# Weight maxima and scales placed elsewhere on VectorE, first steps reordered, high part first in the down projection

## The edit

In the first step VectorE normalises the first rows before it takes the low part of the key weights, and GpSimd waits for those rows before its own low part. The aggregates of the third part of the rows move from the end of step 0 into step 1. The maxima of the weight blocks and their scales move to other places in steps 2 to 6, with a new place, "output", between the low part of outT and that of kT. The relative scales (scale times inverse row maximum) are computed on GpSimd instead of VectorE. The rounding of the last |h| tile is halved between VectorE and ScalarE. In the down projection the passes on the high part of o come first and wait for that part alone; those on the low part follow and wait for it. Ahead of it, 12 filler matmuls replace 20.

```diff
-BUSY_UP, BUSY_GATED, BUSY_PRODUCT, BUSY_TILE, BUSY_DOWN = 10, 8, 52, 9, 20
+BUSY_UP, BUSY_GATED, BUSY_PRODUCT, BUSY_TILE, BUSY_DOWN = 10, 8, 52, 9, 12
...
             pool.wait_ge(s["wk_lo"], 1)
+            pool.wait_ge(s["xn_ready"], 1)
             low_of("wkv_hi", 2, wkv_sb, wkv, slice(D, 2 * D), "wv_lo")
...
+            def relative_scales(ms, a, n, part):
+
+                pool.wait_ge(s["w_scaled"], 1 + ms.start // 2)
+                scl, rel = (blk[:, k, ms, :].rearrange("p m (a n) -> p (m a) n", n=n) for k in (1, 3))
+                pool.tensor_tensor(rel, scl, inv_rows[:, part].unsqueeze(2).to_broadcast([P, a, n]), ALU.mult).then_inc(s["w_relative"], 1)
+
...
             def weight_high(m):
 
-                pool.wait_ge(s["w_scaled"], 1 + m // 2)
+                pool.wait_ge(s["w_relative"], 1 + m // 2)
...
                 if u == 4:
+                    relative_scales(slice(0, 2), 2 * FT, GB, slice(0, 2 * FT))
                     weight_product(0)
                     weight_product(1)
...
             pool.wait_ge(s["xq16_done"], 2)
+            relative_scales(slice(2, 3), CT, DB, slice(2 * FT, 2 * FT + CT))
             weight_product(2)
...
-            def silu_abs(ft):
-
-                act.activation(hq_of[ft], g_sb[:, ft, :], ACT.Identity, scale=FH).then_inc(s["hq_done"], 1)
+            def silu_abs(ft, cols=slice(0, N)):
+
+                act.activation(hq_of[ft][:, cols], g_sb[:, ft, cols], ACT.Identity, scale=FH).then_inc(s["hq_done"], 1)
...
             silu_abs(4)
+            act.wait_ge(s["o_done"], 1)
+            silu_abs(FT - 1, slice(HALF, N))
...
             def down(c):
                 if c:
-                    pe.wait_ge(s["ol_done"], c + 1)
+                    pe.wait_ge(s["oh_done"], c + 1)
...
                 for tt in range(TT):
                     if c == 0:
+                        pe.wait_ge(s["oh_first"], tt + 1)
+                    cols = slice(c * OC + tt * P, c * OC + (tt + 1) * P)
+                    passes(y_ps[c % 4][:, tt, :], [(o16[0][:, ft, cols], wdT[e][:, ft, :]) for ft in range(FT) for e in range(2)], stop=False)
+                    if c == 0:
                         pe.wait_ge(s["ol_first"], tt + 1)
-                    cols = slice(c * OC + tt * P, c * OC + (tt + 1) * P)
-                    passes(y_ps[c % 4][:, tt, :], [(o16[a][:, ft, cols], wdT[e][:, ft, :])
-                                                   for ft in range(FT) for a, e in PASSES]).then_inc(s["down_ready"], 1)
+                    elif tt == 0:
+                        pe.wait_ge(s["ol_done"], c + 1)
+                    passes(y_ps[c % 4][:, tt, :], [(o16[1][:, ft, cols], wdT[0][:, ft, :]) for ft in range(FT)], start=False) \
+                        .then_inc(s["down_ready"], 1)
...
                 if attend:
                     low_part(outT, pv_ps, "outT", u - 1)
+                place_for("output")
                 if project:
                     low_part(kT, slot[1], "kT", u + 1)
...
                 then(dve.tensor_reduce(rows[:, part], by_row(scl), AX.X, ALU.max))
-                then(dve.reciprocal(inv_rows[:, part], rows[:, part]))
-                dve.tensor_tensor(by_row(rel), by_row(scl), inv_rows[:, part].unsqueeze(2).to_broadcast([P, a, n]), ALU.mult) \
-                    .then_inc(s["w_scaled"], 1)
+                dve.reciprocal(inv_rows[:, part], rows[:, part]).then_inc(s["w_scaled"], 1)
...
             stats_of(0)
-            low("wkv", wkv_sb, wkv, "wk_lo")
-            step(0, 0, True, False, False, {"inputs": (lambda: low("wq", wq_sb, wq, "wq_lo"), lambda: stats_of(1)), "queries": (lambda: stats_of(2),)})
-            step(1, 1, True, True, False, {"queries": (lambda: stats_of(3),)})
+            step(0, 0, True, False, False, {"norm": (lambda: low("wkv", wkv_sb, wkv, "wk_lo"),),
+                                            "inputs": (lambda: low("wq", wq_sb, wq, "wq_lo"), lambda: stats_of(1)),
+                                            "queries": (lambda: then(load_stats(2)),)})
+            step(1, 1, True, True, False, {"inputs": (lambda: row_stats(2),), "queries": (lambda: stats_of(3),)})
             dve.wait_ge(s["tanh_done"], 1)
-            step(2, 0, True, True, True, {"end": (lambda: weight_max(0, 0), lambda: weight_max(0, 1))}, normalise=False)
-            step(3, 1, True, True, True, {"sums": (lambda: weight_max(1, 0),), "end": (lambda: weight_max(1, 1),)})
-            step(4, 0, True, True, True, {"sums": (input_scales,), "end": (lambda: weight_max(2, 0),)})
-            step(5, 1, True, True, True, {"sums": (lambda: weight_max(2, 1),)})
-            step(6, 0, True, True, True, {"sums": (down_scales,)})
+            step(2, 0, True, True, True, {"output": (lambda: weight_max(0, 0),), "end": (lambda: weight_max(0, 1), lambda: weight_max(1, 0))},
+                 normalise=False)
+            step(3, 1, True, True, True, {"output": (lambda: weight_max(1, 1),), "end": (input_scales,)})
+            step(4, 0, True, True, True, {"output": (lambda: weight_max(2, 0),), "end": (lambda: weight_max(2, 1),)})
+            step(5, 1, True, True, True, {"end": (down_scales,)})
+            step(6, 0, True, True, True)
...
-            def silu_int(ft):
-                then(dve.tensor_scalar(hq_of[ft], g_sb[:, ft, :], FH, None, ALU.mult))
+            def silu_int(ft, cols=slice(0, N)):
+                then(dve.tensor_scalar(hq_of[ft][:, cols], g_sb[:, ft, cols], FH, None, ALU.mult))
...
                     dve.wait_ge(s["o_done"], 1)
-                    silu_int(5)
-                if 0 < ft < FT - 1:
+                    silu_int(FT - 1, slice(0, HALF))
+                if ft:
                     dve.wait_ge(s["hq_done"], ft)
```

More of the change, by code:

```diff
@@ L198, in build @@
             stats2_done aggr2_done var2_done rstd2_done minus2_done minus_done shift2_done aggr_done xn2_done xmax_done
-            w_max_done w_scaled w_prod w_int_done w_rounded w_rel w16_hi w16_lo wT_ready wTA_done diag_done rowd_ready rowd_done dve_step
+            w_max_done w_scaled w_relative w_prod w_int_done w_rounded w_rel w16_hi w16_lo wT_ready wTA_done diag_done rowd_ready rowd_done dve_step
             xq_int xq_hi xq16_done xqt_ready xqtA_done xqtD_done
@@ L668, in keep_busy, with passes @@
                     pe.matmul(bank[4], ident16[:, :], wdT[0][:, 0:TT, :].rearrange("p f n -> p (f n)"), start=True, stop=True)
-            def passes(dst, pairs, start=True):
+            def passes(dst, pairs, start=True, stop=True):
                 for n, (w, r) in enumerate(pairs):
-                    mm = pe.matmul(dst, w, r, start=start and n == 0, stop=n == len(pairs) - 1)
+                    mm = pe.matmul(dst, w, r, start=start and n == 0, stop=stop and n == len(pairs) - 1)
                 return mm
@@ L1115, in weight_max, with weight_scales @@
                 dve.tensor_reduce(blk[:, 0, m, ns], w_nat[:, m, ns, :], AX.X, ALU.max, apply_absolute_value=True).then_inc(s["w_max_done"], 1)
-            def weight_scales(ms, a, n, part):
-                am, scl, inv, rel = (blk[:, k, ms, :] for k in range(4))
+            def weight_scales(ms, n, part):
+                am, scl, inv = (blk[:, k, ms, :] for k in range(3))
                 by_row = lambda v: v.rearrange("p m (a n) -> p (m a) n", n=n)
@@ L1124, in weight_scales @@
                 then(dve.tensor_reduce(rows[:, part], by_row(scl), AX.X, ALU.max))
-                then(dve.reciprocal(inv_rows[:, part], rows[:, part]))
-                dve.tensor_tensor(by_row(rel), by_row(scl), inv_rows[:, part].unsqueeze(2).to_broadcast([P, a, n]), ALU.mult) \
-                    .then_inc(s["w_scaled"], 1)
+                dve.reciprocal(inv_rows[:, part], rows[:, part]).then_inc(s["w_scaled"], 1)
             def input_scales():
-                weight_scales(slice(0, 2), 2 * FT, GB, slice(0, 2 * FT))
+                weight_scales(slice(0, 2), GB, slice(0, 2 * FT))
             def down_scales():
-                weight_scales(slice(2, 3), CT, DB, slice(2 * FT, 2 * FT + CT))
+                weight_scales(slice(2, 3), DB, slice(2 * FT, 2 * FT + CT))
             dve.wait_ge(s["eps_done"], 4)
```

## What the kernel has to compute

```python
def act_qdq(x):            # ACT_BITS 16: one scale for the whole tensor
    scale = jnp.maximum(jnp.max(jnp.abs(x)) / qmax, 1e-12)
    return jnp.clip(jnp.round(x / scale), -qmax - 1.0, qmax) * scale
def lpbq_dequant(w):       # W_BITS 4: one scale for each block of 32 weights of a row
    wb = w.reshape(O, I // BLOCK, BLOCK)
    s = jnp.maximum(jnp.max(jnp.abs(wb), axis=-1, keepdims=True) / qmax, 1e-12)
    return (jnp.clip(jnp.round(wb / s), -qmax - 1.0, qmax) * s).reshape(O, I)
def ffn(x, w_gate, w_up, w_down):
    x = act_qdq(x)
    up = act_qdq(x @ lpbq_dequant(w_up).T)
    gate = act_qdq(x @ lpbq_dequant(w_gate).T)
    sig = fixed_qdq_u16(jax.nn.sigmoid(gate))
    gate = act_qdq(gate * sig)
    o = act_qdq(gate * up)
    return o @ lpbq_dequant(w_down).T
# xattn: 4 heads of 64, q from x, k and v from ctx (Wq, Wkv), softmax, @ Wo
x = x + jnp.tanh(g_xattn[0]) * xattn(layernorm(x), ctx_1024, mask, Wq, Wkv, Wo)
x = x + jnp.tanh(g_ffn[0]) * ffn(layernorm(x), w_gate, w_up, w_down)
```

## Baseline

| | before |
|---|---|
| time of the profiled execution | 277.99 us |
| its span in the profile | 276.2 us |
| TensorE matmul (PE) busy | 246.8 us (89%) |
| VectorE (DVE) busy | 226.0 us (82%) |
| ScalarE (ACT) busy | 192.6 us (70%) |
| GpSimd (POOL) busy | 114.2 us (41%) |
| mean granted TensorE clock | 0.981 |
| the chain that ended last, by engine | PE 48%, DVE 21%, ACT 19%, issue 6%, POOL 3%, DMA 2% |

### Its profile

One profiled execution on the slowest core, in us unless ns is written; L12 is line 12 of the kernel. 1 busy time (PEld: TensorE's weight loads), 2 busy tenths in 40 slices (PEclk: granted clock), 3 DMA queues, 4 the chain that ended last, 5 costly groups with the idle time before them and its releaser, 6 DMA issues.

```text
span 276.2 us, 5111 instructions
## 1 busy us (share of the span) xinstructions
PE 246.8 (89%) x1842; PEld 176.5 (64%) x1842; DVE 226.0 (82%) x497; ACT 192.6 (70%) x340; POOL 114.2 (41%) x105
## 2 busy tenths in 40 slices
PE   6888999989998999686999999999975978979995
PEld 6777798969886987676645554434422433668884
DVE  2798989898889788687765573699999899999983
ACT  3378777797999683945466537999999991446730
POOL 3475082429595969111400920899403100001230
PEclk9999999999999999797999999999999999979999
DMA  7796101101000000004100000000001990002565
GB/s 248 234 337 211 42 9 31 38 0 39 1 0 1 0 0 1 2 0 157 73 0 2 0 0 0 4 0 0 0 0 39 199 210 12 0 0 25 70 96 117
DMA packets 10146, 15.18 MB, mean 55 GB/s; under 512 B 912, under 2 KB 6032, under 8 KB 10128
## 3 DMA queue, kind: packets, MB, share of 16 engines
q1 hardware_dynamic: 7856, 9.44, 10.3%
q0 software_dynamic: 1728, 4.72, 10.2%
q10 hardware_dynamic: 544, 0.79, 0.8%
HBM read 8.13 MB, written 3.67 MB: 43 GB/s over the span
## 4 chain that ended last, share of the span: by engine, by line
PE 48%; DVE 21%; ACT 19%; issue 6%; POOL 3%; DMA 2%; ACTq 0%; DVEq 0%; POOLq 0%
PE pair L673 19%; PE s_ps L673 14%; ACT xqT L613 4%; PE pair L693 4%; ACT prob L481 3%; PE s_ps L724 3%; DVE prob L1055 3%; POOL prob L311 2%; ACT u_sb L602 2%; ACT w_in L617 2%; PE pair L753 2%; PE pair L663 2%; DMA wkv_sb<-in_L_xattn_Wkv 2%; DVE g_sb L1310 2%; ACT uq L608 1%
## 5 line engine op out<-in xcount | busy, mean ns | idle before, releaser
L673 PE MATMUL s_ps<-xqT,w_in 128*128 128x512 f16 (+1 forms) x240 | 54.2, 379 | 1.5 <-ACT u_sb L602 1.4
L673 PEld LDWEIGHTS s_ps<-xqT,w_in 128*128 128x128 f16 (+1 forms) x240 | 22.9, 98 | 29.3 <-issue 3.4
L311 POOL TENSOR_TENSOR prob<-prob,inv_sum 128x1024 f32<-128x1024 f32 x14 | 26.5, 1896 | 31.9 <-DVE inv_sum L1066 31.9
L481 ACT ACTIVATE prob<-prob,neg_max 128x256 f32<-128x256 f32 x64 | 31.8, 501 | 6.0 <-DVE neg_max L1061 6.0
L668 PE MATMUL pair<-wdT,ident 128*128 128x512 f16 x116 | 26.2, 379 | 4.1 <-DVE row_max L1310 2.4
L387 POOL TENSOR_SCALAR gq<-g_sb,f_gate,ones 128x1024 int16<-128x1024 f32 x12 | 23.1, 1943 | 13.0 <-DVE f_gate L1253 13.0
L409 POOL DMA_DIRECT2D out_x<-w_in x6 | 5.2, 873 | 49.0 <-DVE w_in L1357 49.0
L1055 DVE CUSTOM_DVE_ANT_0 prob<-s_ps,mask_add 128x256 f32<-128x256 f32 x64 | 23.2, 419 | 1.7 <-PE s_ps L724 1.6
L668 PEld LDWEIGHTS pair<-wdT,ident 128*128 128x128 f16 x116 | 11.2, 99 | 17.9 <-DVE row_max L1310 3.4
L331 POOL TENSOR_TENSOR w_nat<-w_nat,blk 128x1536 f32<-128x1536 f32 x6 | 16.7, 2790 | 8.8 <-DVE xq L1222 8.7
L673 PE MATMUL s_ps<-wdT,u_sb 128*128 128x256 f16 x144 | 17.9, 289 | 2.0 <-DVE u_sb L1350 2.0
(11 more groups left out here) (177 smaller groups left out, 603.2 us busy)
## 6 DMA issues: line engine op xcount, KB each, us to landing
uq<-u_sb POOLq DMA_DIRECT2D x6, 512.0 KB, 9.3
ctx_sb<-in_ctx SPq DMA_DIRECT2D x8, 256.0 KB, 3.8
out_x<-x_all SPq DMA_DIRECT2D x8, 256.0 KB, 3.1
out_x<-w_in POOLq DMA_DIRECT2D x6, 256.0 KB, 4.0
x_all<-in_x SPq DMA_DIRECT2D x1, 1024.0 KB, 12.2
w_nat<-in_L_ffn_w_gate SPq DMA_DIRECT2D x1, 768.0 KB, 14.1
w_nat<-in_L_ffn_w_up SPq DMA_DIRECT2D x1, 768.0 KB, 15.4
w_nat<-in_L_ffn_w_down SPq DMA_DIRECT2D x1, 768.0 KB, 12.1
```

The source lines that it names most:

```text
L311: pool.tensor_tensor(prob[:, qt, :, :], prob[:, qt, :, :], inv_sum[:, qt * H:(qt + 1) * H].unsqueeze(2).to_broadcast([P, H, M]), ALU.mult) \
L481: last = act.activation(prob[:, qt, h, :], prob[:, qt, h, :], ACT.Exp, bias=neg_max[:, qt, h:h + 1], scale=SCALE, accum_out=psum_row[:, k: ...
L673: mm = pe.matmul(dst, w, r, start=start and n == 0, stop=n == len(pairs) - 1)
```

## Expected

The prediction saw VectorE's chain of waits bounding the first steps, and mostly TensorE the middle steps and the down projection from its fourth chunk. 1.0 + 1.2 + 0.9 + 1.2 = 4.3 us, from 276.4 to 272.1, taken as 272.3 us; range 270.5 to 274.8.

## On the chip

Change in run time: -1.1%.

The kernel after takes 273.85 us (median of 5 runs, 273.28 to 277.48), the kernel before 277.04 us in the same comparison (276.23 to 277.65). The ratio is 0.9885, with a 95% interval of 0.9856 to 0.9914: faster by 1.2%, 3.2 us.

The account below looks back on a forecast made before the run.

Parts of the forecast that it names:

- First steps: First steps: putting the rows first frees about 0.5 us, moving the aggregates behind the first row maxima 0.5 us; together 1.0 us.
- the chain of waits goes through VectorE: First steps: key weights' low part runs ahead of normalised rows, third-part aggregates ahead of first row maxima; freeing both gives 1.0 us.
- Middle steps: Steps 4 and 6: TensorE no longer waits for outT behind VectorE's weight scales; 1.2 us and 0.9 us gained.
- Down projection: Fourth chunk on: starting on the high part saves the 0.95 us low product and the gap behind it; counted 1.2 us.
- Sharing the |h| rounding: Last |h| rounding: sharing it brings nothing, since VectorE then waits for ScalarE's fifth tile, which comes no earlier.
- The way to the slower side: Down projection: two or three more slow TensorE stretches after gaps, plus scales colliding with step 3's end, give 278 us; slower 0.04.

## Afterwards

### Why the prediction was right or wrong

The forecast was 272.3 us, within 270.5 to 274.8 us, faster by over 0.5% with a chance of 0.84. Measured were 273.85 us against 277.04 us. The direction and the range held, but 4.3 us were forecast and 3.2 us came; one of the four terms failed.

**First steps, forecast 1.0 us (0.5 us for normalising the first rows ahead of the low part of the key weights, 0.5 us for moving the aggregates of the third row part behind the first row maxima): worth nothing.** The step that failed is "the chain of waits goes through VectorE", taken to mean that what VectorE frees comes out at the end. VectorE did free more than forecast: the first row maxima start at 14.53 us in the kernel after and at 16.10 us in the kernel before with an earlier context load. Two other limits lay right behind.

One is made by the change itself: the aggregates moved behind the maxima release GpSimd's root, minus mean and shift (1.41 us) only at 19.5 us, and in GpSimd's program order these stand, in both kernels, in front of the two divisions that step 2 waits for. With the context load early and the aggregates moved, the divisions ended at 24.68 us; with the aggregates put back they ended near 23.35 us, and the root had started at 15.98 us. The times of these two kernels, 271.57 and 271.15 us, don't part them; the traces do. Both halves of the forecast were thus wrong in size, and the second in sign. With the context load early, step 2's transposes stood at 24.76 us in the kernel before, at 23.39 us with the rows first and the aggregates unmoved, and at 24.72 us with both: a gain of 1.37 us where 0.5 us were forecast, and a loss of 1.33 us where a gain of 0.5 us was. The first gain was larger because the change also holds GpSimd's low part back until the rows are normalised, which then took 0.73 us instead of 1.68 us; the forecast had put nothing for that.

The other limit is the load of the context of batch 2, which SyncE issues at about 17 us, behind weight loads that nobody needs yet, and which lands 9.0 to 9.7 us later. With that load moved ahead of two of the weight loads, the kernel after took 271.57 us (ratio to before 0.9817, 0.9766 to 0.9868) instead of 273.85 us (0.9885, 0.9856 to 0.9914), and step 2's context transposes started at 25.43 us instead of 26.97 us. The first steps' change alone, in the kernel before, gave a ratio of 1.0036 (1.0006 to 1.0066). I read VectorE's and TensorE's rows there and not when the load lands, which the trace of before had: issued at 17.62 us and landing up to 9.0 us later, so by 26.6 us, just ahead of the transposes at 26.70 us.

**Middle steps, forecast 1.2 + 0.9 us: right, by the mechanism named.** Step 4 lost the 0.96 us that TensorE stood for outT behind VectorE's scales, and the two steps around it took 1.20 us less. Steps 5 and 6 took 0.87 us less, because after outT the division on GpSimd, itself behind ScalarE's exponentials, is the next limit: it ended at 93.08 us, and step 7's transposes on it ran at 93.14 us. It had started 24.63 us after step 5's first transposes, where before took 25.03 us, so it moved 0.40 us and not the 0.6 to 0.9 us forecast; the steps still gained 0.87 us, since in the kernel before the division was through at 91.74 us and TensorE, behind its wait for outT, reached these transposes only at 92.27 us. With only the weights' maxima and scales moved in the kernel before, it took 274.52 us against 276.59 us, ratio 0.9929, and its trace shows the same two numbers.

**Down projection, forecast 1.2 us: right, slightly small.** The fourth chunk starts on its high part, and comes 1.35 us earlier, the low product of 0.95 us and the 0.4 us that VectorE comes to it after ScalarE has written the high part. With this part alone the kernel took 275.25 us against 276.59 us, ratio 0.9947. The 5.77 us of the second chunk, at the low clock, which the prediction took for a danger, became 4.10 us at full clock. The prediction had no term for that; by an estimate it is up to 0.3 us of the 1.35 us, as 1.18 us of idle time behind it would have absorbed most of a slow chunk.

**Sharing the |h| rounding, forecast nothing: nothing.** VectorE's own rounding fell from 1.28 us to 0.75 us, and its wait for ScalarE's fifth tile grew from 0.44 us to 0.97 us. The stretch from ScalarE's first |up| tile to the last product is the same in both chains, 21.37 us (208.84 to 230.21, and 209.63 to 231.00).

**The way to the slower side** was put in the down projection, with more stretches of low clock there. None came there. One came elsewhere: in the slowest execution of the kernel after, TensorE waited 1.41 us for the division and 1.38 us for the load, the granted clock went to 0.50 from 26 us on, and 2.85 us were lost. The Trainium skill, "TensorE: Matmul & The Clock Gate", section "HAM oscillation — how this bites in real kernels", describes a loop whose matmuls wait for a DMA and then go on at the low clock. This trace agrees in the order of events, a wait of 1.38 us and then 0.50, but such a wait is not enough by itself: with the weights' part alone TensorE waited 1.48 us for the same load and the clock stayed at 1.00; there it had been busy 2.91 us of the 4 us before 26 us, in the kernel after 1.74 us.

The main cause of the measured gain of 3.2 us is thus the maxima and scales moved out of outT's way, 2.1 us in steps 3 to 6, and the down projection that starts on its high part, 1.35 us: 3.4 us by the traces. Alone these two parts gave 2.0 and 1.5 us by the ratios, and the first steps' part cost 1.0 us, each within about 1 us. The 1.0 us forecast for the first steps was taken by a load and by a root.

### What to carry to other kernels

Before crediting a shorter chain in an early stage, look for the landing time of every load that the next stage waits for: one that lands 0.1 us ahead of its reader is a floor that no busy share shows. When work is moved on one engine, follow what it releases on the others: released later, a root and its two products (1.41 us) held back the very divisions that mattered, which stand behind them in program order. Work that finishes within existing slack, such as a rounding behind a longer wait, is worth nothing until the slack is gone.

### What the runs showed of the hardware

The first normalisation on VectorE (L1040 before, two instructions) took 1.68 us while GpSimd's low part ran, from 6.87 to 8.24 us, and 0.73 us in the kernel after, which holds GpSimd back until it is done. In step 5 of the kernel after, the reverse happened; its timeline:

```profile
79.79 2.78 POOL L332 TENSOR_TENSOR w<-w_nat,blk 128x1536 f16<-128x1536 f32 x1
...
81.46 1.15 DVE L1139 TENSOR_SCALAR blk<-blk 128x48 f32<-128x48 f32 x1
```

A scale of 48 columns took 1.15 us and ended at 82.61 us, just after GpSimd's product at 82.57 us; before, the same one took 0.16 us beside an idle GpSimd. The Trainium skill, "SBUF — State Buffer", section "Who interferes with whom", says that VectorE and GpSimd share a pair of ports, which such instructions of VectorE can take, and that the later one blocks until the earlier one is through. Both numbers agree. So do the relative scales of before, which the change took off VectorE: 0.80 us for 96 columns in step 4, ending at 61.03 us just after GpSimd's division at 60.92 us, and 1.18 us for only 48 columns in step 6, ending at 88.48 us just after the division at 88.42 us. The slow scale put 1.08 us on the chain at the end of step 5 of the kernel after. Little of it can come back, as GpSimd's second division of step 6 ended at 93.08 us and held the transposes at 93.14 us as well; what these steps would take without it wasn't tried.

Issuing a DMA can itself be long: SyncE's issue of the up weights took 4.49 us and of the down weights 3.67 us, where the first loads took 0.40 to 0.46 us each. In the run with the early load in the kernel before, the context load issued in that place took 4.79 us and the up weights after it 1.25 us, so the length goes with the place in the queue and not with the load. Why the queue is held there stays open.

At the very start, the same transposes and matmuls take different times from execution to execution: the first keys' 12 matmuls took 2.38 us in the trace of before and 1.66 to 1.70 us in the seven others, while the granted clock reads 1.00 there in the windows of both kernels. This alone put that trace's step 2 about 1.3 us later than the 24.7 us of the others with the old first steps, and it made the room for gain in the first steps look larger than it is. Its cause wasn't found.
